# A gated cross-attention block with a quantized feed-forward: another order of the first two batches and of the steps after them

## The chip, the cores and the metric

One core of one Trainium2 chip runs the whole program. The time is the device time of one execution in microseconds; three executions of the kernel before took 461.03, 462.75 and 463.26 us. A fourth was recorded by the hardware profiler. Engines: TensorE (PE, its weight loads PEld), VectorE (DVE), ScalarE (ACT), GpSimd (POOL) and SyncE (SP), each with a queue of its own that is worked off in order; they meet through semaphores.

## The reference

Eight batches of 256 tokens with 512 features. Cut to what is computed:

```
x = x + tanh(g_xattn) * mha(layernorm(x), ctx, ctx)           # 16 heads of 32, causal, softmax
x = x + tanh(g_ffn)   * ffn(layernorm(x))

def bit_linear(x, w, b, dim_in):
    x_norm = x / sqrt(mean(x*x) + 1e-6) * dim_in ** -0.5
    scale  = 127 / clip(max(abs(x_norm)), 1e-5)                # per token
    x_q    = clip(round(x_norm * scale), -128, 127) / scale
    w_q    = sign(w) * mean(abs(w))
    return x_q @ w_q.T + b

ffn(x) = bit_linear(gelu(bit_linear(x, w1, b1, 512)), w2, b2, 2048)   # exact gelu
```

## The kernel before

Every engine has a program written out by hand; there is no scheduler, so the order of the calls in the code is the order in which an engine works, and a wait at the head of a queue holds all that stands behind it.

The main loop runs over steps n = 0 to 9. Step n does the attention of batch n, prepares q and k of batch n + 2 and the scores of batch n + 1, and does the feed-forward of batch f = n - 2; y = n - 1 is the batch whose feed-forward input is made in between. So steps 0 and 1 have attention without feed-forward, and steps 8 and 9 feed-forward without attention. A batch has two tiles t of 128 tokens. In the code `after` is n + 2, `attn`, `ffn`, `prep` and `prep2` say which parts a step has.

Attention. q and k are split into half-precision parts (`q_high`, `k_high` on ScalarE, `q_low`, `k_low` on VectorE) and turned by DMA transposes from SP (`turn_qk`, line 326), half the heads at a time. k is scaled by a power of two from its largest value: `k_largest` (VectorE, tile `k_amax`), `spread_k` (TensorE, line 781), `k_largest_all` and `k_scales`. `scores` makes the scores of a head, `row_max` takes their maxima (line 1118; heads 10 and 11 of batch n are made at the start of step n, 0 to 9 during step n - 1), `split_max`, `turn_max` and `spread_max` put the maxima as extra rows into q, `shifted(n, p)` makes the shifted scores of a pair of heads (lines 826, 827), `exp` follows on ScalarE, `mask_probs` on GpSimd (line 523), `times_v` on TensorE (line 840), `keep_oT` on ScalarE, `turn_back` on TensorE and `scale_att` on VectorE. The residual is added by GpSimd (`add_residual`), its last quarter by VectorE (`late_residual`).

Feed-forward. `y_group`, `y_stats`, `y_centre` (tile `w_y`), GpSimd's `gain_of_y` (tile `gain_y`), `y_limit`, `y_round` make the rounded y; GpSimd's `split_dq` splits its inverse scale into three parts (tile `dq_parts`). `turn_y` turns y on TensorE, `up(f, k)` is one of eight pieces of the up projection into the banks `ps_f[0]` and `ps_f[1]`, `gelu` and `square` are ScalarE's, `largest_h` VectorE's, `rms_gain` and `rms_limit` GpSimd's; `round_h` rounds one half of h on VectorE and the other on GpSimd, `move_h` turns it by DMA, `down(f, t, half)` is the down projection of a tile, `keep_down` takes it out of its bank, `finish` adds the residual, `store` writes it.

The weights come in eight pieces of 1 MB (four of w1, four of w2) through four stages that share the memory of h, h_int and hT. `load_weights` starts a piece's DMA from ScalarE's queue; `take_weights` takes the signs on ScalarE and, for the pieces in `summed_by_act`, the sum of the absolute values; `sum_weights` does the sum of the others on VectorE. `add_weights`, `total_mag` and `weight_scales` make the scales, on which TensorE waits at the end of step 1.

## Time and profile before

| | us |
|---|---|
| runs, median (lowest to highest) | 462.75 (461.03 to 463.26) |
| profiled execution | 463.92 |
| its span | 462.20 |
| busy in the span: TensorE | 319.2 (69%) |
| VectorE | 288.1 (62%) |
| ScalarE | 244.0 (53%) |
| GpSimd | 213.5 (46%) |
| mean granted clock of TensorE | 0.874 |

The page lists busy times, groups of instructions and waits. A wait is the idle time of an engine in front of an instruction, with the instruction that released it. The granted clock is a share of TensorE's full 2.4 GHz. Share of the chain that ended last: TensorE 46%, VectorE 22%, GpSimd 10%, "issue" 9%, ScalarE 5%, DMA 4%.

### The profile page before, as it was taken

To read this page: it belongs to the slowest core of one execution; us is meant where nothing else is said; L and a number is where in the kernel's file an instruction comes from. 1 tells how busy PE (TensorE), PEld (TensorE's weight loads), DVE (VectorE), ACT (ScalarE), POOL (GpSimd) and SP (SyncE) were. 2 spreads that over 40 slices of the span, in tenths; PEclk is the share of its full clock that TensorE was granted. 3 is DMA by queue.
4 is the path that set the end of the run, shared out by engine and by line. 5 is a ranking of instruction groups with operands and counts; after the bars stand their busy time and mean duration, and the time that the engine had idled before them with its cause. 6 is when DMAs were issued, how large, how long until landed. Compare 5 with 4: busy or idle time off the path is not lost.

```text
span 462.2 us, 6194 instructions
## 1 busy us (share of the span) xinstructions
PE 319.2 (69%) x1994; PEld 173.1 (37%) x1994; DVE 288.1 (62%) x713; ACT 244.0 (53%) x358; POOL 213.5 (46%) x387
## 2 busy tenths in 40 slices
PE   0053765576856887498938878498839882988695
PEld 0021443353423543255414543264425541543242
DVE  5749468969385665939495756939482838064442
ACT  1925483296463717374743826374835373549550
POOL 6500341242336632756346541765364636556851
PEclk9998597699795989688996989698968997799899
DMA  5999825601642069202942078205720402030424
GB/s 209 376 211 335 167 94 150 124 1 47 144 83 47 2 148 216 47 1 47 216 107 42 17 174 175 48 0 103 171 46 1 70 23 46 1 70 23 93 45 136
DMA packets 112623, 46.85 MB, mean 101 GB/s; under 512 B 103760, under 2 KB 103760, under 8 KB 112080
## 3 DMA queue, kind: packets, MB, share of 16 engines
q1 hardware_dynamic: 109904, 38.07, 38.2%
q10 hardware_dynamic: 2688, 8.39, 4.7%
q8 instruction: 16, 0.26, 0.2%
q14 instruction: 15, 0.12, 0.1%
HBM read 17.05 MB, written 4.19 MB: 46 GB/s over the span
## 4 chain that ended last, share of the span: by engine, by line
PE 46%; DVE 22%; POOL 10%; issue 9%; ACT 5%; DMA 4%; SPq 3%; POOLq 0%; ACTq 0%; DVEq 0%
PE ps_f L917 9%; PE ps_f L894 9%; PE ps_q L840 9%; DVE neg_max L1118 5%; PE ps_s L826 3%; SPq L326 2%; PE ps_f L896 2%; PE ps_f L854 2%; DVE q_src L1071 2%; PE ps_s L806 2%; PE ps_s L803 2%; DMA hT<-h_int 2%; DVE q_stack L1139 2%; POOL pT L523 2%; DMA b_row<-in_b 2%
## 5 line engine op out<-in xcount | busy, mean ns | idle before, releaser
L1118 DVE TENSOR_REDUCE neg_max<-ps_s 128x3 f32<-128x384 f32 x128 | 65.8, 553 | 78.7 <-PE ps_s L806 78.6
L676 ACT ACTIVATE pT<-ps_s,exp_scale 128x768 f32<-128x768 f32 x64 | 57.7, 902 | 97.1 <-PE ps_s L827 96.1
L840 PE MATMUL ps_q<-pT,v_aug 128*64 128x256 f32 (+1 forms) x512 | 69.2, 401 | 29.7 <-POOL pT L523 29.4
L523 POOL TENSOR_SCALAR_AFFINE_SELECT pT<-pT 128x256 f32<-128x256 f32 x128 | 54.7, 453 | 68.9 <-ACT pT L676 67.8
L894 PE MATMUL ps_f<-w_sign,yT 128*128 128x512 f16 x256 | 68.9, 393 | 10.3 <-ACT yT L650 6.2
L662 ACT ACTIVATE h<-ps_f,dq_y 128x512 f32<-128x512 f32 x64 | 42.9, 683 | 29.1 <-PE ps_f L896 28.6
L840 PEld LDWEIGHTS ps_q<-pT,v_aug 128*64 128x64 f32 x512 | 36.6, 161 | 57.9 <-POOL pT L523 34.3
L801 PE MATMUL ps_s<-k_stack,q_stack 96*128 96x128 f16 x128 | 31.1, 243 | 32.0 <-DMA k_stack<-k_src 20.3
L826 PE MATMUL ps_s<-q_stack,k_stack 128*128 128x256 f16 x128 | 34.1, 319 | 22.6 <-ACT pT L676 22.6
L917 PE MATMUL ps_f<-w_sign,hT 128*128 128x512 f16 x192 | 46.9, 394 | 1.0 <-DMA hT<-h_int 1.0
L1227 DVE TENSOR_REDUCE amax_h<-h 128x1 f32<-128x1024 f32 x32 | 38.6, 1212 | 9.6 <-ACT h L662 9.6
L483 POOL TENSOR_TENSOR gain_y<-w_y,minus_half 128x2 f32<-128x2 f32 x8 | 6.5, 819 | 75.5 <-DVE w_y L1185 75.5
L806 PE MATMUL ps_s<-mask,ident_b 128*128 128x256 bf16 x128 | 40.2, 314 | 0.0
L803 PE MATMUL ps_s<-k_stack,q_stack 96*128 96x256 f16 x128 | 39.9, 312 | 0.0
L894 PEld LDWEIGHTS ps_f<-w_sign,yT 128*128 128x128 f16 x256 | 24.8, 101 | 40.2 <-ACT yT L650 9.9
L668 ACT ACTIVATE junk<-h 128x1024 bf16<-128x1024 f32 x32 | 33.7, 1052 | 0.4
L854 PE MATMUL ps_f<-ident_f,oT 128*128 128x128 f32 x128 | 25.4, 293 | 10.0 <-DVE att L1150 7.7
L685 ACT ACTIVATE oT<-ps_q 128x256 f32<-128x256 f32 x64 | 24.4, 384 | 13.2 <-PE ps_q L840 13.2
L534 POOL TENSOR_TENSOR x_mid<-x_in,att 128x256 f32<-128x256 f32 x24 | 17.4, 726 | 28.6 <-DVE att L1150 28.6
L801 PEld LDWEIGHTS ps_s<-k_stack,q_stack 96*128 96x128 f16 x128 | 13.6, 106 | 44.0 <-issue 30.8
L1146 DVE RECIPROCAL inv_sum<-ps_f 128x8 f32<-128x8 f32 x32 | 6.5, 204 | 37.1 <-PE ps_f L854 37.1
L827 PE MATMUL ps_s<-q_stack,k_stack 128*128 128x128 f16 x128 | 29.5, 249 | 0.0
(136 smaller groups left out, 620.7 us busy)
## 6 DMA issues: line engine op xcount, KB each, us to landing
x_in<-in_x SPq DMA_DIRECT2D x8, 512.0 KB, 3.4
v_in<-in_ctx SPq DMA_DIRECT2D x8, 512.0 KB, 4.6
out_y<-y_out SPq DMA_DIRECT2D x16, 256.0 KB, 2.3
h<-in_w1T ACTq DMA_DIRECT2D x2, 1024.0 KB, 11.7
h<-in_w2T ACTq DMA_DIRECT2D x2, 1024.0 KB, 6.4
h_int<-in_w1T ACTq DMA_DIRECT2D x1, 1024.0 KB, 13.9
hT<-in_w1T ACTq DMA_DIRECT2D x1, 1024.0 KB, 15.9
h_int<-in_w2T ACTq DMA_DIRECT2D x1, 1024.0 KB, 5.3
```

Source lines behind the costliest of these rows:

```text
L523: last = pool.affine_select(out=diag, in_=diag, pattern=[[0, 2], [1, P]], compare_op=ALU.is_ge, fill=0.0, base=0, channel_multiplier=-1)
L662: act.activation(h[t][:, part * 512:(part + 1) * 512], ps_f[k % 2][:, :], ACT.Gelu, scale=dq_y[f % 2][:, t:t + 1]).then_inc(gelu_done, 1)
L676: act.activation(pT[p % 4][:], ps_s[0][:, :, 0:CAUSAL], ACT.Exp, scale=exp_scale[n % 2][:]).then_inc(exp_done, 1)
L801: pe.matmul(s[:, 0:P], q[:, 0:P], k[:, 0:P], start=True, stop=False, skip_group_check=True)
L803: pe.matmul(s[:, P:CAUSAL], q[:, P:S], k[:, 0:S], start=False, stop=False, skip_group_check=True)
L806: pe.matmul(diag, ident_b[:], mask[:, None, :].to_broadcast((P, 2, P)), start=False, stop=True, skip_group_check=True).then_inc(scores_rea ...
L826: pe.matmul(s[:, 0:S], k[:, 0:P], q[:, 0:S], start=True, stop=True)
L840: last = pe.matmul(ps_q[p % 2][2 * HD * j:2 * HD * (j + 1), 0, queries], v_aug[:, k, 2 * p + j, :], pT[p % 4][:, j, keys], start=k == 0, s ...
L894: pe.matmul(ps_f[k % 2][:, :], yT[:, c, t, :], w1_sign[:, c, cols], start=c == 0, stop=False)
L917: last = pe.matmul(bank, hT[t][:, i, :], w2_sign[:, i, :], start=False, stop=i == NI - 1)
L1118: dve.tensor_reduce(neg_max[:, :, ORDER[i]], score_bank(i)[:, 0:CAUSAL].rearrange("p (s k) -> p s k", k=P), AX.X, ALU.max, negate=True).th ...
L1227: dve.tensor_reduce(amax_h[:, t, half:half + 1], h[t][:, cols], AX.X, ALU.max, apply_absolute_value=True).then_inc(amax_h_ready, 1)
```

## The change

At the start only weight pieces 0 and 1 are loaded; 2 and 3 follow when the keys of batch 0 are turned, the others one by one. ScalarE also sums piece 3. In step 0, `spread_k(2)`, q and k of batch 2 and `split_b1` move to later places, and VectorE's part of step 0 is written out on its own. In the other steps VectorE makes y between the row maxima of heads 10 to 15 and takes `k_largest` there too; the first row maxima of the next batch come before `round_h`; `k_low` comes after the last residual. GpSimd does `gain_of_y` and `split_dq` early and `finish` of tile 1 last before the mask. On TensorE `turn_y` comes right after the scores of heads 10 and 11, and the down projection of tile 1 stands in two halves between pieces of the up projection, in a bank of its own (`ps_q[1]`). `store` and `move_h` of the two tiles alternate on SP. The diff, shown eight spaces to the left:

```diff
...
 
+def down_bank(f, t):
+
+    if f >= alone:
+        return ps_s[f - alone][:, t, :]
+    return ps_q[1][:].rearrange("p a b -> p (a b)") if t else ps_f[0][:, :]
+
 
...
         if 1 <= f <= alone:
-            for t in range(NT):
-                store(f - 1, t)
+            store(f - 1, 0)
         if f >= 0:
-            for t in range(NT):
-                move_h(f, t)
+            move_h(f, 0)
+        if 1 <= f <= alone:
+            store(f - 1, 1)
+        if f >= 0:
+            move_h(f, 1)
     for f in (alone, last_attn):
...
             copy_v(n)
-        if 1 <= f <= alone:
-            finish(f - 1, 1)
-        if ffn:
-            add_b2(f)
         if 0 <= y < B:
...
         if ffn:
+            add_b2(f)
+        if 1 <= y < B:
+            split_dq(y)
+        if ffn:
             rms_gain(f, 0)
...
             rms_back(f, 0)
-        if 1 <= y < B:
-            split_dq(y)
+        if 1 <= f <= alone:
+            finish(f - 1, 1)
         if ffn and not attn:
...
 
-    summed_by_act = (0, 1, 2, 4, 7)
+    summed_by_act = (0, 1, 2, 3, 4, 7)
 
...
     act.wait_ge(v_loaded[0], 16)
-    for piece in range(WB):
-        load_weights(piece)
+    load_weights(0)
+    load_weights(1)
     act.wait_ge(small_loaded, 64)
...
         act.wait_ge(out_stored[t], 16 * (f + CREDIT))
-        act.activation(y_out[t][:], ps_f[0][:, :], ACT.Copy,
+        act.activation(y_out[t][:], down_bank(f, t), ACT.Copy,
                        scale=dq_h[f % 2][:, t:t + 1]).then_inc(down_kept, 1)
...
     take_weights(0)
-    take_weights(1)
     q_high(1)
     k_high(1)
+    for stacked in k_stacked[0]:
+        act.wait_ge(stacked, STACKED)
+    load_weights(2)
+    load_weights(3)
+    take_weights(1)
     load_weights(4)
-    load_weights(5)
-    take_weights(2)
-    load_weights(6)
 
...
         if ffn:
-            if 1 <= f <= alone:
-                keep_down(f - 1, 1)
             for t in range(NT):
...
             gelu(f, 4)
+            if 1 <= f <= alone:
+                keep_down(f - 1, 1)
             gelu(f, 5)
-            if not attn:
-                square(f, 1, 0)
+            square(f, 1, 0)
             gelu(f, 6)
...
             exp(n, 2)
-            if ffn:
-                square(f, 1, 0)
             keep_oT(n, 0)
...
             if n == 0:
-                take_weights(3)
-                load_weights(7)
+                load_weights(5)
             if n == 1:
...
             keep_oT(n, 2)
-            if after < B:
+            if n and after < B:
                 q_high(after)
...
             keep_oT(n, 3)
+            if n == 0:
+                take_weights(2)
             if n == 1:
...
             keep_oT(n, 4)
-            if after < B:
+            if n and after < B:
                 k_high(after)
...
         if n == 0:
+            q_high(2)
+            k_high(2)
+            take_weights(3)
+            load_weights(6)
             take_weights(4)
+            load_weights(7)
         if n == 1:
...
         pe.wait_ge(k_amax_ready, n + 1)
-        if n >= 3:
-            pe.wait_ge(oT_ready, PAIRS * (n - 2))
-        elif n >= 1:
+        if n >= 2:
+            pe.wait_ge(oT_ready, PAIRS * max(n - 2, 1))
+        elif n == 1:
             pe.wait_ge(k_top_ready, n)
...
             pe.wait_ge(v_ready, n + 1)
-            pe.wait_ge(k_top_ready, min(n + 3, B))
+            pe.wait_ge(k_top_ready, min(n + 3, B) if n else 2)
+        if p == 1 and n >= 3:
+            pe.wait_ge(down_kept, NT * (n - 2) + CREDIT)
         if p >= 2 or n:
...
             pe.wait_ge(bias_ready, f)
+            pe.wait_ge(down_kept, NT * alone + CREDIT)
         else:
...
             elif f:
-                pe.wait_ge(down_kept, NT * f + CREDIT)
+                pe.wait_ge(down_kept, NT * f - 1 + CREDIT)
         elif k == 1:
...
 
-    def down_bank(f, t):
-
-        return ps_f[0][:, :] if f < alone else ps_s[f - alone][:, t, :]
-
     def down(f, t, half):
...
             else:
-                pe.wait_ge(down_kept, NT * f + 1 + CREDIT)
+                pe.wait_ge(bias_ready, f + 2)
             pe.matmul(bank, offset[:], w2_part[:], start=True, stop=False)
...
     spread_k(0)
-    for i in range(HALF):
-        scores(0, i)
+    scores(0, 0)
+    scores(0, 1)
     spread_k(1)
-    for i in range(HALF, AHEAD):
+    for i in range(2, AHEAD):
         scores(0, i)
...
             scores(n, 11)
-        if 1 <= f <= alone:
-            down(f - 1, 1, 0)
-            down(f - 1, 1, 1)
+        if ffn:
+            for t in range(NT):
+                turn_y(f, t)
         if attn:
...
         if ffn:
-            for t in range(NT):
-                turn_y(f, t)
             for k in range(3):
                 up(f, k)
+        if 1 <= f <= alone:
+            down(f - 1, 1, 0)
         if attn:
...
             up(f, 4)
+            if 1 <= f <= alone:
+                down(f - 1, 1, 1)
             up(f, 5)
...
             up(f, 6)
-        if n + 2 < B:
+        if n and n + 2 < B:
             spread_k(n + 2)
...
                 scores(1, i)
+            spread_k(2)
         if n == 1:
...
     k_largest(1)
-    split_b1()
-    row_max(0, *range(HALF))
+    row_max(0, 0, 1)
     k_largest_all(1)
     k_scales(1)
-    row_max(0, 8, 9)
+    row_max(0, *range(2, AHEAD))
 
...
         if attn:
-            row_max(n, 10, 11, 12, 13, 14, 15)
+            row_max(n, 10, 11)
+        if 0 <= y < B:
+            y_stats(y, y_group(y, 3))
+            y_centre(y)
+        if attn:
+            row_max(n, 12, 13)
+        if 0 <= y < B:
+            y_limit(y)
+            y_round(y)
+            if y:
+                scale_y(y)
+        if n and prep2:
+            k_largest(after)
+        if attn:
+            row_max(n, 14, 15)
             split_max(n)
...
             scale_exp(n + 1)
-        if 0 <= y < B:
-            sums = y_group(y, 3)
+        if ffn:
+            largest_h(f, 0, 0)
         if attn:
...
             k_low(1)
-            sum_weights(3)
-        if prep2:
-            k_largest(after)
-        if ffn:
-            largest_h(f, 0, 0)
-        if 0 <= y < B:
-            y_stats(y, sums)
-            y_centre(y)
+            stats1(2)
+            split_b1()
+            scale_att(0, 0)
+            norm1(2)
+            y_group(0, 0)
+            row_max(1, 0, 1)
+            scale_att(0, 1)
+            k_largest(2)
+            row_max(1, 2, 3)
+            scale_att(0, 2)
+            y_group(0, 1)
+            row_max(1, 4, 5)
+            scale_att(0, 3)
+            late_residual(0, 3)
+            row_max(1, 6, 7, 8, 9)
+            k_largest_all(2)
+            k_scales(2)
+            q_low(2)
+            y_group(0, 2)
+            k_low(2)
+            continue
         if ffn:
...
             k_largest_all(after)
-        if 0 <= y < B:
-            y_limit(y)
-            y_round(y)
-            if y:
-                scale_y(y)
+        if ffn:
+            largest_h(f, 1, 0)
+        if n and prep:
+            row_max(n + 1, 0, 1)
         if ffn:
...
                 finish(alone, 0)
-            largest_h(f, 1, 0)
         if not attn:
...
             continue
-        if prep2:
-            stats1(after)
         if ffn:
             largest_h(f, 1, 1)
+        if prep2:
+            stats1(after)
         if n and prep:
-            row_max(n + 1, 0, 1)
+            row_max(n + 1, 2, 3)
         if prep2:
...
             k_scales(after)
-        if n and prep:
-            row_max(n + 1, 2, 3)
         scale_att(n, 0)
...
             q_low(after)
-        if n == 0:
-            row_max(1, 0, 1)
         scale_att(n, 1)
-        if n == 0:
-            row_max(1, 2, 3)
-        elif prep:
+        if prep:
             row_max(n + 1, 6, 7)
-        if n == 1:
-            sum_weights(5)
         if ffn:
             round_h(f, 1)
-        if n == 0:
-            row_max(1, 4, 5)
-        elif prep:
+        if prep:
             row_max(n + 1, 8, 9)
-        y_group(n, 1)
-        if prep2:
-            k_low(after)
         scale_att(n, 2)
+        y_group(n, 1)
         scale_att(n, 3)
         late_residual(n, 3)
+        if prep2:
+            k_low(after)
         y_group(n, 2)
-        if n == 0:
-            row_max(1, 6, 7, 8, 9)
         if n == 1:
+            sum_weights(5)
             sum_weights(6)
```

On GpSimd, in step 3, from the copy of v to the first masks, before (`y_out` is `finish`, `b_gated` is `add_b2`, `inv_dq` begins `split_dq`, `h_int` is `round_h`, `pT` is the mask):

```order
L443 TENSOR_SCALAR v_aug<-v_in,tanhs 128x32x32
L507 TENSOR_TENSOR y_out<-y_out,x_mid 128x512
L514 TENSOR_TENSOR x_mid<-x_mid,b_gated 128x1024
L483 TENSOR_TENSOR gain_y<-w_y,minus_half 128x2
L450 TENSOR_SCALAR w_h<-ssq 128x1
...
L478 TENSOR_SCALAR h_int<-h,qs_h 128x1024
L470 TENSOR_SCALAR dq_h<-lim_h,w_scale 128x1
L492 TENSOR_SCALAR inv_dq<-inv_y,inv_w 128x2
...
L523 AFFINE_SELECT pT<-pT 128x2x128 x4
```

and in the change:

```order
L451 TENSOR_SCALAR v_aug<-v_in,tanhs 128x32x32
L491 TENSOR_TENSOR gain_y<-w_y,minus_half 128x2
L522 TENSOR_TENSOR x_mid<-x_mid,b_gated 128x1024
L500 TENSOR_SCALAR inv_dq<-inv_y,inv_w 128x2
...
L458 TENSOR_SCALAR w_h<-ssq 128x1
...
L486 TENSOR_SCALAR h_int<-h,qs_h 128x1024
L478 TENSOR_SCALAR dq_h<-lim_h,w_scale 128x1
L515 TENSOR_TENSOR y_out<-y_out,x_mid 128x512
L531 AFFINE_SELECT pT<-pT 128x2x128 x4
```

`gain_y` and `inv_dq` moved to the front, `finish` of tile 1 from the front to the place right before the masks.

On VectorE, at the start of step 2, before (`neg_max` are the row maxima, `max_hl` the split maxima, `q_stack` their copies, `amax_h` is `largest_h`):

```order
L1118 TENSOR_REDUCE neg_max<-ps_s 128x3 x6
L1125 TENSOR_TENSOR neg_max<-neg_max 128x16
...
L1167 BN_STATS bn_y<-x_mid 128x6 x2
...
L1139 COPY q_stack<-maxT 32x3072
L1079 TENSOR_REDUCE k_amax<-v_in 128x1
L1227 TENSOR_REDUCE amax_h<-h 128x1
L1176 BN_AGGR mv_y<-bn_y 128x2 x2
L1178 TENSOR_REDUCE end_y<-ends_y 128x4
L1185 TENSOR_SCALAR w_y<-mv_y 128x2
```

and in the change:

```order
L1132 TENSOR_REDUCE neg_max<-ps_s 128x3 x2
L1181 BN_STATS bn_y<-x_mid 128x6 x2
...
L1199 TENSOR_SCALAR w_y<-mv_y 128x2
...
L1132 TENSOR_REDUCE neg_max<-ps_s 128x3 x2
L1216 TENSOR_SCALAR lim_y<-amax_y,gain_y 128x1 x2
...
L1093 TENSOR_REDUCE k_amax<-v_in 128x1
L1132 TENSOR_REDUCE neg_max<-ps_s 128x3 x2
L1139 TENSOR_TENSOR neg_max<-neg_max 128x16
```

All of y and `k_amax` moved from behind the copies of the maxima to a place ahead of the last two row maxima.

On VectorE, in step 0, after the copies of the maxima of batch 0, before (`q_src` and `k_src` are the low parts of batch 1, `mag_part` the sum of piece 3, `bn_q` the statistics of batch 2):

```order
L1071 TENSOR_TENSOR q_src<-xn,q_src 128x16x32 x2
L1109 SCALAR_TENSOR_TENSOR k_src<-v_in,k_scale,k_src 128x16x32 x2
L1251 TENSOR_REDUCE mag_part<-hT 128x1
L1079 TENSOR_REDUCE k_amax<-v_in 128x1
L1085 TENSOR_REDUCE k_top<-ps_q 128x1
L1049 BN_STATS bn_q<-x_in 128x6 x2
```

and in the change:

```order
L1085 TENSOR_TENSOR q_src<-xn,q_src 128x16x32 x2
L1123 SCALAR_TENSOR_TENSOR k_src<-v_in,k_scale,k_src 128x16x32 x2
L1063 BN_STATS bn_q<-x_in 128x6 x2
...
L1160 RECIPROCAL inv_sum<-ps_f 128x8
L1164 TENSOR_TENSOR att<-ps_f,inv_sum 128x2x128
...
L1093 TENSOR_REDUCE k_amax<-v_in 128x1
```

The sum of piece 3 is gone from VectorE, and `k_amax` of batch 2 now stands behind attention of batch 0.

## Rows read from the trace of the kernel before

**Rows 1.** Windows by half step: length, busy PE, PEld, DVE, ACT, POOL, clock, DMA.

```profile
0.00:116.33 116.33, 56.44 (x377) 32.69 (x377) 83.20 (x200) 60.72 (x69) 34.82 (x68) 0.87 0.62 170
116.33:142.54 26.21, 16.11 (x85) 7.87 (x86) 17.41 (x46) 13.20 (x19) 11.82 (x24) 0.78 0.58 118
142.54:166.31 23.77, 20.27 (x146) 12.27 (x147) 14.49 (x36) 14.21 (x23) 13.13 (x27) 0.86 0.14 27
217.56:244.70 27.14, 17.05 (x104) 8.71 (x102) 19.80 (x52) 13.76 (x20) 13.48 (x22) 0.92 0.70 153
244.70:268.52 23.82, 20.32 (x145) 12.19 (x146) 14.49 (x36) 14.21 (x23) 13.06 (x27) 0.86 0.14 26
319.92:345.73 25.81, 17.55 (x103) 9.07 (x100) 18.18 (x47) 13.77 (x20) 13.28 (x22) 0.88 0.58 121
345.73:365.43 19.70, 18.97 (x145) 11.57 (x146) 8.45 (x23) 10.36 (x19) 10.97 (x25) 0.90 0.13 24
365.43:392.45 27.02, 16.35 (x97) 8.11 (x94) 17.18 (x44) 13.76 (x20) 13.28 (x22) 0.90 0.24 42
392.45:411.16 18.71, 17.32 (x122) 9.88 (x122) 5.19 (x15) 10.37 (x19) 11.33 (x25) 0.87 0.16 31
411.16:462.20 51.04, 39.34 (x187) 17.20 (x184) 21.84 (x43) 23.71 (x40) 26.70 (x43) 0.97 0.31 73
```

**Rows 2.** Waits of the whole span: microseconds in total, times, longest.

```profile
PE ps_q L840 <- POOL pT L523: 29.4, 9, 5.8
...
PE ps_q L781 <- DVE k_amax L1079: 24.9, 7, 7.7
...
PE ps_s L801 <- DMA k_stack<-k_src: 20.3, 1, 20.3
```

**Rows 3.** Timeline of SP's queue at the start: start, length, what.

```profile
13.04 8.61 SPq L326 DMA_TRANSPOSE q_stack<-q_src  x2
21.75 4.21 SPq L326 DMA_TRANSPOSE k_stack<-k_src  x2
...
42.87 3.15 SPq L326 DMA_TRANSPOSE q_stack<-q_src  x2
46.11 2.63 SPq L326 DMA_TRANSPOSE k_stack<-k_src  x2
```

**Rows 4.** Window between the first exps of batches 0 and 1, as rows 1.

```profile
49.30:86.50 37.20, 23.31 (x163) 13.67 (x163) 25.68 (x70) 18.96 (x25) 11.24 (x22) 0.78 0.59 137
```

**Rows 5.** Timeline of VectorE: the sum of weight piece 3, and a `k_low`.

```profile
44.68 2.28 DVE L1251 TENSOR_REDUCE mag_part<-hT 128x1 f32<-128x2048 f32 x1
...
214.97 1.41 DVE L1109 SCALAR_TENSOR_TENSOR k_src<-v_in,k_scale,k_src 128x512 f16<-128x512 f32 x2
```

**Rows 6.** Timeline of TensorE in step 4.

```profile
218.34 3.62 PE L917 MATMUL ps_f<-w_sign,hT 128*128 128x512 f16 x16
...
238.95 0.28 PE L826 MATMUL ps_s<-q_stack,k_stack 128*128 128x256 f16 x1 [2.66 <-ACT pT L676]
...
244.70 1.55 PE L840 MATMUL ps_q<-pT,v_aug 128*64 128x256 f32 x8 [4.68 <-POOL pT L523]
```

**Rows 7.** Timeline of GpSimd in step 4.

```profile
222.76 1.26 POOL L507 TENSOR_TENSOR y_out<-y_out,x_mid 128x512 f32<-128x512 f32 x1 [2.50 <-ACT y_out L692]
...
236.30 0.81 POOL L483 TENSOR_TENSOR gain_y<-w_y,minus_half 128x2 f32<-128x2 f32 x1 [9.96 <-DVE w_y L1185]
...
240.50 1.62 POOL L478 TENSOR_SCALAR h_int<-h,qs_h 128x1024 f16<-128x1024 f32 x1 [0.20 <-POOL qs_h L464]
...
243.87 1.50 POOL L523 TENSOR_SCALAR_AFFINE_SELECT pT<-pT 128x256 f32<-128x256 f32 x4
```

**Rows 8.** Windows: VectorE's stretch to the mask, and TensorE after it.

```profile
240.39:244.98 4.59, 0.28 (x2) 0.28 (x4) 4.52 (x8) 0.01 (x1) 4.04 (x11) 0.51 0.60 112
244.70:252.00 7.30, 7.30 (x36) 3.68 (x37) 2.83 (x9) 4.31 (x8) 3.57 (x9) 0.59 0.06 11
```

**Rows 9.** Timeline of TensorE in the tail.

```profile
431.03 0.28 PE L871 MATMUL ps_q<-ident_b,dq_parts 128*9 128x128 bf16 x2 [3.67 <-POOL dq_parts L501]
```

More of the change, by code:

```diff
@@ L541, in _ @@
                     copy_v(n)
-                if 1 <= f <= alone:
-                    finish(f - 1, 1)
+                if 0 <= y < B:
+                    gain_of_y(y)
                 if ffn:
                     add_b2(f)
-                if 0 <= y < B:
-                    gain_of_y(y)
+                if 1 <= y < B:
+                    split_dq(y)
                 if ffn:
@@ L1304, in _ @@
                 if attn:
-                    row_max(n, 10, 11, 12, 13, 14, 15)
+                    row_max(n, 10, 11)
[4 more added lines that the diff above has]
+                    row_max(n, 12, 13)
+                if 0 <= y < B:
+                    y_limit(y)
[6 more added lines that the diff above has]
+                    row_max(n, 14, 15)
                     split_max(n)
@@ L1327, in _ @@
                     k_largest_all(after)
-                if 0 <= y < B:
-                    y_limit(y)
-                    y_round(y)
-                    if y:
-                        scale_y(y)
+                if ffn:
+                    largest_h(f, 1, 0)
+                if n and prep:
+                    row_max(n + 1, 0, 1)
                 if ffn:
@@ L1345, in _ @@
                     continue
+                if ffn:
+                    largest_h(f, 1, 1)
                 if prep2:
                     stats1(after)
-                if ffn:
-                    largest_h(f, 1, 1)
                 if n and prep:
-                    row_max(n + 1, 0, 1)
+                    row_max(n + 1, 2, 3)
                 if prep2:
@@ L1362, in _ @@
                     q_low(after)
-                if n == 0:
-                    row_max(1, 0, 1)
                 scale_att(n, 1)
-                if n == 0:
-                    row_max(1, 2, 3)
-                elif prep:
+                if prep:
                     row_max(n + 1, 6, 7)
+                if ffn:
+                    round_h(f, 1)
+                if prep:
+                    row_max(n + 1, 8, 9)
+                scale_att(n, 2)
+                y_group(n, 1)
+                scale_att(n, 3)
+                late_residual(n, 3)
+                if prep2:
+                    k_low(after)
+                y_group(n, 2)
                 if n == 1:
                     sum_weights(5)
-                if ffn:
-                    round_h(f, 1)
-                if n == 0:
-                    row_max(1, 4, 5)
-                elif prep:
-                    row_max(n + 1, 8, 9)
-                y_group(n, 1)
-                if prep2:
-                    k_low(after)
-                scale_att(n, 2)
-                scale_att(n, 3)
-                late_residual(n, 3)
-                y_group(n, 2)
-                if n == 0:
-                    row_max(1, 6, 7, 8, 9)
-                if n == 1:
                     sum_weights(6)
```

## The prediction

> **What bounds the kernel now.** I read the windows by half step first, then the waits, then the order of time on each engine inside one step. A step n is counted here from the scores of heads 10 and 11 of batch n; its first half ends where the probabilities of batch n meet V for the first time (`times_v(n,0)`), its second half where the next step's scores 10 begin. The profiled execution is 463.92 us, of which 462.20 is span and 1.72 lies around it; the median of the three plain runs is 462.75, 1.17 below it. The start takes 116.33 us, step 2 49.98, step 4 50.96, step 6 45.51, step 7 45.73, the tail 51.04 [rows 1]; steps 3 and 5 follow from the ends of their neighbours (217.56 - 166.31 = 51.25 and 319.92 - 268.52 = 51.40).
>
> No engine is full: in the first half of step 4 TensorE is busy 17.05 of 27.14 us, VectorE 19.80, GpSimd 13.48. In the second half TensorE is busy 20.32 of 23.82 and sets the pace. So it is a chain of waits, and the waits say where. TensorE waits 29.4 us in all for GpSimd's causal mask, up to 5.8 at once, 24.9 us for `k_amax`, up to 7.7, and 20.3 us once for the first keys of batch 0 [rows 2]. The reader is to see in step 4 that the second pair of shifted scores is done soon after 238.95, and that TensorE then stands still 4.68 us until 244.70 [rows 6]. GpSimd is the late one, and why is in its own rows: it stood idle 9.96 us for VectorE's `w_y`, then did `gain_y` at 236.30, the limits, the rounding of h (1.62 us), `split_dq`, and only at 243.87 the mask [rows 7]. It is a queue in order behind one late small operation.
>
> **The change part by part.**
>
> *Start, weights two at a time.* The transposes of the first queries take 8.61 us while four weight pieces stream in, the same pair for batch 1 takes 3.15; the keys' pair takes 4.21 against 2.63 [rows 3]. With two pieces still to come I take the later figures: (8.61 - 3.15) + (4.21 - 2.63) = 7.0 us earlier first scores. Bounds: 0, if the two remaining pieces and x, v of batch 1 hold the transposes as long, and 7.0. The Trainium skill, "DMA: Bandwidth & Descriptors", Specifications, gives 435 GB/s as the ceiling of the DMA engines; two pieces of 1,048 KB less are worth 4.8 us by that, an estimate from the page, and the total below would be 2.2 higher. The rows decide for 7.0, since they hold the transposes themselves.
>
> *Start, `spread_k(2)` to the end of step 0.* Its wait of 7.7 us [rows 2] stands before the first shifted scores; VectorE is then in `sum_weights(3)` (2.28 us) [rows 5] and what precedes it. About 1.1 us of that wait the copies of the maxima need anyway, so 6.6 go. The first exp of batch 0 comes at 49.3 - 7.0 - 6.6 = 35.7.
>
> *Step 0, parts of batch 2 later.* From the first exp of batch 0 to that of batch 1 it was 37.20 us, with VectorE busy 25.68 [rows 4]. Now the low parts of batch 1 (2.7), `k_amax` (1.2), `split_b1` (0.8) and the rounding of y(0) (1.9) fall into this stretch too, and q and k of batch 2 stand in front of the scores 10 to 15 of batch 1: 25.7 + 6.6 = 32.3 busy. VectorE idled 11.5 in it; I keep 8.5, as it must still wait for the attention of batch 0, which now has a 3.8 us weight piece on ScalarE in its middle. 40.8 us, so the first exp of batch 1 is at 76.5, 10.0 earlier than 86.5. With 5 or 12 idle it is 13.5 or 6.5. Sums on ScalarE of piece 3 fall after batch 0's attention, where that engine has nothing else; if that cover goes, they cost 1.9.
>
> *Step 1.* `sum_weights(5)` moves behind the last group of y, into the chain that ends in the weight scale on which TensorE waits: 2.28 us [rows 5], and about 0.7 for `k_low`, now after the last residual. The start gains 10.0 - 3.0 = 7.0 (bounds 3.5 and 10.5, from the idle time).
>
> *Steps 2 to 7, first half.* The down projection of tile 1 (3.62 us for its 16 matmuls) [rows 6] leaves the front of the step for the middle of the up projection and a bank of its own; TensorE does the same work in another order, so this alone gives nothing, but y turns 3.7 us sooner and the DMA of hT, which it once waited for, gets time. What counts is VectorE and GpSimd. VectorE's 19.80 us of the first half contain 4.52 (the stretch 240.39 to 244.98: rounding, two maxima, statistics) that now lie behind the point where GpSimd gets its last input [rows 8]. In front of it 19.80 - 4.52 = 15.3 remain, plus `k_low` with 1.41 [rows 5], which now comes after the last residual, plus some 0.8 of hops and the maxima's turn through TensorE: the largest of h, half 1, is known 17.5 us after the scores 10. `gain_y`, `add_b2` and `split_dq` are done by then, as y is handled before the scores 12. GpSimd still has the second limit, the inverse and the scale (1.5 of the 3.4 us between `gain_y` and the rounding), the rounding itself (1.62), dq (0.3), now also `finish` of tile 1 (1.26) before the mask, and half a microsecond of mask [rows 7]: 17.5 + 5.2 = 22.7, with TensorE's hop 23.0. The other branch, the first exp, was done at 238.95, 21.4 after the scores 10 [rows 6]; without the `k_amax` wait in front of the last up projection (some 1.5 us in a step) and a little more it ends at 19.5. It is earlier, so GpSimd remains the last to come. 23.0 against 27.14 in step 4. Step 2 finds VectorE without the 4 us of leftover work from the step before: 20.0 against 26.21. Steps 6 and 7 have no `k_amax` (1.2): 21.8 against 25.81 and 27.02.
>
> *Second half.* Here TensorE is the bound, with half the clock in front: granted 0.59 on average in 244.70 to 252.00, busy all 7.30 us [rows 8]. At full clock (2.4 GHz) the same work is 7.30 x 0.59 = 4.3, so 3.0 us hang on the clock. The idle stretches before it shrink from 2.66 + 4.68 us [rows 6] to about 2.5 + 2.6; I take half of the 3.0 as regained, and 0.8 for `scale_att(n,2)`, now ahead of `k_low`: 21.5 us in steps 2 to 5. In steps 6 and 7, without new q and k, 19.0 and 18.2 against 19.70 and 18.71. Bounds per half: 24 (nothing gained) and 19.9.
>
> Steps together: step 2 49.98 - 41.5 = 8.5; step 3 51.25 - 44.5 = 6.7; step 4 6.5; step 5 6.9; step 6 45.51 - 40.8 = 4.7; step 7 45.73 - 40.0 = 5.7. Sum 39.0.
>
> *Tail.* The wait of 3.67 us for `dq_parts` at 431.03 [rows 9] goes, since `split_dq` no longer stands behind the rounding; late next is ScalarE with its last squares of batch 6, so I take 3.0, and 0.5 for matmuls at half clock after the gap. 3.5 (1 to 4.5). The largest of half 1 now stands before the rounding of half 0 and delays that by some 2 us in the last batch; cover is the 1.62 us and more that TensorE waits for the last hT.
>
> Sum: 7.0 + 39.0 + 3.5 = 49.5, or 463.9 - 49.5 = 414.4 for an execution like the profiled one, 413.2 for a median run. A sum takes every chain as closed; small waits that no line names are left out, and I add 0.6 us for each of six steps: **417**.
>
> **The rivals.**
>
> *VectorE or hT takes the place of the mask.* The row maxima of batch n+1's first heads now stand before VectorE's rounding of h. They wait for scores that follow the first exp. By my count the rounding ends at 21.7 after the scores 10, hT lands 3.3 later at 25.0, and TensorE is there at 25.6: 0.6 of margin. For it: the margin, and VectorE busy 34 of 51 us, which in 44 would be 78%. Against: it loses no work. If steps give half, 417 + 19.5 = 436.
>
> *The clock stays low.* If the second halves begin at half clock (1.2 GHz) as long as now, 1.5 x 6 = 9 is lost: 426. Never low: 408. The trace has idle of 4.68 followed by a mean clock of 0.59 [rows 6, 8]. The Trainium skill, "TensorE: Matmul & The Clock Gate", HAM oscillation, says that idle stretches between bursts put the array back to half its clock each time round a loop; by that rule, as two idle stretches remain, the time is the 426. The trace agrees that it falls after a gap; no row here shows two short ones.
>
> *The start gives nothing*, because batch 2's parts now hold up the scores of batch 1, or the late weights collide with batch 1's transposes: 424.
>
> *Slower.* One place: y and `k_amax` (some 5.7 us) now stand in VectorE's queue before the maxima 14 and 15, which everything in the attention waits for. `y_limit` waits there for GpSimd's `gain_y`, `k_amax` for v of batch n+2, whose load is issued only after `copy_v(n)`. In before none of this stood in front of the maxima. Each us that they come late costs a us in all six steps; from 49.5 / 6 = 8.3 us per step the change is slower, and with 10 it is 474. Against it: GpSimd stood idle 9.96 us at this place [rows 7].
>
> **How the numbers follow.** The forecast (the sum within some 8 us) 0.50; VectorE or hT 0.16; low clock 0.15; start without gain 0.10; still faster than the sum (clock never low, more idle time closed) 0.04; slower 0.05. The range of the forecast itself is 407 to 426; to hold the time 8 times in 10 it goes to 402 below and 440 above, where the first rival lies. A difference of 0.5%, 2.3 us, is about what a measurement of this kernel can tell from none. Faster by more 0.92, within 0.03, slower 0.05.
>
> **What would show it.** First scores near 21 and first exp of batch 0 near 36; the first exp of batch 1 near 76; scores 10 of batch 2 near 109. In the steps: TensorE's wait for the mask under 3 us each, no wait for `k_amax`, GpSimd's wait for `w_y` early in the step and harmless, steps of 44 to 46 us. It is wrong if steps stay near 50, if TensorE waits for maxima or for `h_moved` in place of the mask, or if the down projection of tile 1 now stops ScalarE.

## The result, and the profile after

The changed kernel takes 425.92 us (median of four executions, 425.38 to 427.48) against 462.36 of the kernel before, measured beside it. The ratio is 0.922 with a 95% interval of 0.918 to 0.926. The forecast was 417 within 402 to 440: right side, inside the range, but 8.9 us too fast. The narrower range that the prediction gave half the chance, 407 to 426, holds it only at its very end, and the sum without the 3.6 us added for unnamed waits, 413.2, is 12.7 too fast.

The profiled execution took 425.45 us, 423.40 of it span, so the two spans differ by 38.80 us. The windows of the changed kernel, cut as in [rows 1] (first half: scores 10 of a batch to its first product with V), have the same columns:

```profile
0.00:109.93 109.93, 56.46 (x377) 31.63 (x377) 81.31 (x199) 62.73 (x71) 35.20 (x68) 0.89 0.69 180
109.93:130.07 20.14, 15.71 (x85) 8.41 (x86) 17.40 (x42) 14.35 (x21) 11.23 (x24) 0.84 0.63 131
130.07:151.02 20.95, 19.36 (x146) 11.68 (x147) 15.28 (x39) 13.27 (x21) 13.48 (x27) 0.90 0.23 40
198.16:223.74 25.58, 17.66 (x102) 9.10 (x101) 23.44 (x52) 15.11 (x22) 13.12 (x21) 0.92 0.66 143
223.74:245.62 21.88, 20.29 (x145) 11.93 (x146) 13.73 (x37) 13.29 (x21) 12.99 (x27) 0.86 0.30 50
291.62:316.08 24.46, 17.56 (x102) 8.99 (x101) 22.22 (x50) 15.11 (x22) 13.12 (x21) 0.91 0.54 109
316.08:336.43 20.35, 20.20 (x145) 11.88 (x146) 8.79 (x24) 9.44 (x17) 11.24 (x26) 0.85 0.26 53
336.43:358.70 22.27, 16.11 (x96) 8.10 (x95) 19.07 (x45) 15.00 (x22) 13.19 (x21) 0.95 0.20 43
358.70:377.07 18.37, 17.11 (x121) 9.80 (x122) 5.19 (x15) 9.44 (x17) 11.78 (x26) 0.88 0.22 48
377.07:423.40 46.33, 37.53 (x184) 16.99 (x184) 23.91 (x43) 23.83 (x40) 25.37 (x42) 1.00 0.38 81
```

The reader is to see VectorE, the third busy time: in the first half of step 4 it is busy 23.44 of 25.58 us, where it was 19.80 of 27.14 [rows 1]. Laid beside the forecast (steps 3 and 5 from the neighbours' ends, 151.02 to 198.16 and 245.62 to 291.62):

| | before | forecast | after | saved, forecast | saved, measured |
|---|---|---|---|---|---|
| start | 116.33 | 109.3 | 109.93 | 7.0 | 6.40 |
| step 2 | 49.98 | 41.5 | 41.09 | 8.5 | 8.89 |
| step 3 | 51.25 | 44.5 | 47.14 | 6.7 | 4.11 |
| step 4 | 50.96 | 44.5 | 47.46 | 6.5 | 3.50 |
| step 5 | 51.40 | 44.5 | 46.00 | 6.9 | 5.40 |
| step 6 | 45.51 | 40.8 | 44.81 | 4.7 | 0.70 |
| step 7 | 45.73 | 40.0 | 40.64 | 5.7 | 5.09 |
| tail | 51.04 | 47.5 | 46.33 | 3.5 | 4.71 |

The waits of the changed kernel (microseconds in total, times, longest), to set against [rows 2]:

```profile
PE ps_s L824 <- DVE max_hl L1145: 18.8, 7, 7.1
...
PE ps_s L813 <- DMA k_stack<-k_src: 15.7, 1, 15.7
...
PE ps_q L854 <- POOL pT L531: 14.8, 10, 3.0
...
PE ps_q L793 <- DVE k_amax L1093: 7.2, 1, 7.2
```

The mask holds TensorE for 14.8 us in place of 29.4, never over 3.0. The wait for `k_amax` is left only at the very start. New is the first row, which was 2.6 us before: the maxima of a batch now come late, from VectorE, whose share of the chain that ended last went from 22% to 40%. Its longest wait, 7.1 us, lies in step 1, where y and `k_amax` stand in VectorE's queue ahead of the last maxima and no operation is unusually long; the forecast has that in its 40.8 us. In steps 3 to 5 it is 2.6 us each. Why is in the order of time, here VectorE in steps 1 and 3, with TensorE's turn of the maxima (start, length, what):

```profile
70.73 0.16 DVE L1208 TENSOR_TENSOR amax_y<-end_y 128x2 f32<-128x2 f32 x1
...
152.40 2.26 DVE L1123 SCALAR_TENSOR_TENSOR k_src<-v_in,k_scale,k_src 128x512 f16<-128x512 f32 x2
...
158.03 0.17 DVE L1199 TENSOR_SCALAR w_y<-mv_y 128x2 f32<-128x2 f32 x1
...
159.16 2.34 DVE L1208 TENSOR_TENSOR amax_y<-end_y 128x2 f32<-128x2 f32 x1
161.42 1.01 DVE L1132 TENSOR_REDUCE neg_max<-ps_s 128x3 f32<-128x384 f32 x2
...
166.87 0.28 PE L824 MATMUL ps_s<-ident_h,max_hl 128*32 128x128 f16 x2 [2.59 <-DVE max_hl L1145]
...
169.69 1.22 DVE L1241 TENSOR_REDUCE amax_h<-h 128x1 f32<-128x1024 f32 x1
```

and GpSimd in step 3:

```profile
152.18 1.29 POOL L451 TENSOR_SCALAR v_aug<-v_in,tanhs 128x1024 f32<-128x1024 f32 x1
158.28 0.87 POOL L491 TENSOR_TENSOR gain_y<-w_y,minus_half 128x2 f32<-128x2 f32 x1 [4.82 <-DVE w_y L1199]
159.12 2.35 POOL L522 TENSOR_TENSOR x_mid<-x_mid,b_gated 128x1024 f32<-128x1024 f32 x1
...
172.66 1.13 POOL L486 TENSOR_SCALAR h_int<-h,qs_h 128x1024 f16<-128x1024 f32 x1 [0.20 <-POOL qs_h L472]
173.87 0.27 POOL L478 TENSOR_SCALAR dq_h<-lim_h,w_scale 128x1 f32<-128x1 f32 x1
174.10 1.26 POOL L515 TENSOR_TENSOR y_out<-y_out,x_mid 128x512 f32<-128x512 f32 x1
175.32 1.95 POOL L531 TENSOR_SCALAR_AFFINE_SELECT pT<-pT 128x256 f32<-128x256 f32 x4
```

`amax_y` works on two numbers per partition. In step 1, where GpSimd has no `add_b2`, it takes 0.16 us; in step 3 it begins 0.04 us after that addition and ends with it (161.50 and 161.47), 2.34 us long. The page counts this as busy time and not as a wait. Eight `amax_y` took 1.3 us before and 16.5 now, which is 15.2 of the 16.9 us by which VectorE's busy time grew (288.1 to 305.0). `k_low` (tile `k_src`) shows 2.26 us beside GpSimd's copy of v, where it had 1.41 [rows 5].

### The profile page after: what moved, and what is told of

Its sections match the earlier page's. It is cut to its first block, busy times and chain, and to the rows that moved or that the text cites. A ratio compares the mean times of both kernels' runs of the same rounds, so it can differ in the third digit from the quotient of the medians.

```text
span 423.4 us, 6175 instructions
## 1 busy us (share of the span) xinstructions
PE 311.8 (74%) x1980; PEld 169.8 (40%) x1994; DVE 305.0 (72%) x712; ACT 248.2 (59%) x360; POOL 213.3 (50%) x387
## 4 chain that ended last, share of the span: by engine, by line
DVE 40%; PE 32%; POOL 10%; issue 6%; ACT 6%; DMA 3%; SPq 2%; ACTq 0%; POOLq 0%; DVEq 0%
PE ps_q L854 10%; DVE neg_max L1132 8%; PE ps_f L928 5%; PE ps_s L838 3%; DVE amax_y L1208 3%; DVE amax_h L1241 3%; POOL pT L531 3%; DVE k_src L1123 3%; PE ps_f L909 3%; DVE bn_y L1181 2%; POOL h_int L486 2%; ACT pT L684 2%; DVE ends_y L1183 2%; DVE ends_y L1182 2%; PE ps_f L868 2%
## 5 line engine op out<-in xcount | busy, mean ns | idle before, releaser
L531 POOL TENSOR_SCALAR_AFFINE_SELECT pT<-pT 128x256 f32<-128x256 f32 x128 | 57.7, 477 | 58.8 <-ACT pT L684 57.6
L854 PE MATMUL ps_q<-pT,v_aug 128*64 128x256 f32 (+1 forms) x512 | 66.0, 386 | 15.0 <-POOL pT L531 14.8
L909 PE MATMUL ps_f<-w_sign,yT 128*128 128x512 f16 x256 | 66.0, 380 | 6.2 <-ACT yT L658 5.6
L854 PEld LDWEIGHTS ps_q<-pT,v_aug 128*64 128x64 f32 x512 | 35.4, 156 | 42.3 <-POOL pT L531 21.1
L838 PEld LDWEIGHTS ps_s<-q_stack,k_stack 128*128 128x128 f16 x128 | 13.7, 107 | 38.3 <-ACT pT L684 25.0
```

Of the source, the lines that this page charges most:

```text
L531: last = pool.affine_select(out=diag, in_=diag, pattern=[[0, 2], [1, P]], compare_op=ALU.is_ge, fill=0.0, base=0, channel_multiplier=-1)
L838: pe.matmul(s[:, 0:S], k[:, 0:P], q[:, 0:S], start=True, stop=True)
L854: last = pe.matmul(ps_q[p % 2][2 * HD * j:2 * HD * (j + 1), 0, queries], v_aug[:, k, 2 * p + j, :], pT[p % 4][:, j, keys], start=k == 0, s ...
L909: pe.matmul(ps_f[k % 2][:, :], yT[:, c, t, :], w1_sign[:, c, cols], start=c == 0, stop=False)
```

## The experiments

Theory: VectorE is held while GpSimd's addition runs, 2.2 us a step on the path to the mask. Rivals: VectorE's queue is simply too full, or (rival two of the prediction) the clock took the time.

**e1, `add_b2` elsewhere.**

```
             if 0 <= y < B:
                 gain_of_y(y)
-            if ffn:
-                add_b2(f)
...
                 mask_probs(n, 1)
+                add_b2(f, 0)
...
                     rms_back(f, 1)
+                    add_b2(f, 1)
```

> The changed kernel with GpSimd's add_b2 taken out from behind gain_of_y and put, tile by tile, into the second half of the step (behind the masks of pair 1 and behind the second limits). Theory 1: in the changed kernel VectorE's amax_y, an operation on 128x2 numbers, takes 2.34 us in seven steps because it starts just after GpSimd's add_b2 of 2.35 us and is held until that ends; 2.2 us in each of steps 2 to 7 then lie on the path to the mask. amax_y goes to about 0.16 us, the first halves of steps 3 to 5 from 25.6 to 23.4, time 425.9 - 6 x 2.2 = 413 us. Theory 2: VectorE's queue is simply too full there and amax_y is long for a reason of its own; then amax_y stays at 2.3 us and the time at 424 to 427. Theory 3: the other branch (ScalarE's exp) is right behind, or the add now holds masks up: amax_y falls, but the time stays above 420.

413.4 us (412.15 to 415.94). VectorE in step 3 with TensorE's turn of the maxima, then the first product with V:

```profile
157.96 0.16 DVE L1211 TENSOR_TENSOR amax_y<-end_y 128x2 f32<-128x2 f32 x1
158.04 1.02 DVE L1135 TENSOR_REDUCE neg_max<-ps_s 128x3 f32<-128x384 f32 x2
...
163.51 0.29 PE L827 MATMUL ps_s<-ident_h,max_hl 128*32 128x128 f16 x2 [0.41 <-DVE max_hl L1148]
...
166.32 1.22 DVE L1244 TENSOR_REDUCE amax_h<-h 128x1 f32<-128x1024 f32 x1
...
173.24 1.55 PE L857 MATMUL ps_q<-pT,v_aug 128*64 128x256 f32 x8 [2.19 <-POOL pT L531]
```

TensorE's wait for the maxima falls from 2.59 to 0.41 us, and the first half of steps 3 and 4 is 23.41 us, 2.17 less, as the theory said; the six first halves together are 11.4 us shorter. In step 7 it is 22.12 for 22.27: there the hold was not on the path, for in e1 VectorE waits 2.08 us for the turned maxima, which stand in TensorE's queue behind the down projection and a piece of the up projection. The same addition, in two pieces and at another time of the step, is worth 12.5 us.

**e2, the same addition left in place, `amax_y` with one operand.**

```
-order.mark(dve.tensor_tensor(amax_y[:], end_y[:, 0], end_y[:, 1], ALU.max))
+order.mark(dve.tensor_reduce(amax_y[:], end_y[:].rearrange("p a t -> p t a"), AX.X, ALU.max))
```

> The changed kernel with amax_y made by a reduction over one operand instead of the maximum of two operands; add_b2 stays where it is. Theory 1 in its narrow form: VectorE is held beside GpSimd's add only where it reads two operands from SBUF (other reductions beside GpSimd's work keep their time in the trace). Then amax_y takes about 0.2 us, the maxima of heads 12 and 13 come 2.2 us sooner, and the next operation that can be held, lim_y or qs_y, ends it: a gain of 1 us per step (420) if it is held, 2.2 us per step (413) if not. Theory 2: every operation that follows w_y there is late whatever its form: amax_y or what comes next takes the 2.3 us, 425 to 427.

416.19 us (415.34 to 416.96). VectorE and GpSimd in step 3:

```profile
158.36 2.35 POOL L522 TENSOR_TENSOR x_mid<-x_mid,b_gated 128x1024 f32<-128x1024 f32 x1
158.39 0.16 DVE L1208 TENSOR_REDUCE amax_y<-end_y 128x2 f32<-128x4 f32 x1
158.46 1.01 DVE L1132 TENSOR_REDUCE neg_max<-ps_s 128x3 f32<-128x384 f32 x2
159.39 0.33 DVE L1217 TENSOR_SCALAR lim_y<-amax_y,gain_y 128x1 f32<-128x1 f32 x2
159.75 0.17 DVE L1220 RECIPROCAL inv_y<-lim_y 128x2 f32<-128x2 f32 x1
159.95 0.77 DVE L1230 SCALAR_TENSOR_TENSOR qs_y<-gain_y,inv_y 128x2 f32<-128x2 f32 x1
```

Four operations pass beside the same addition unharmed. `lim_y` also lists two tiles, but takes `gain_y` as a single number per partition. The first that again reads two whole operands from SBUF, `qs_y`, is held until the addition ends (160.71 and 160.72); in the changed kernel, where no addition runs beside it, it takes 0.16 us. So what counts is the form of the operation beside the addition, and a full queue, of VectorE or of GpSimd, is out as the reason, since the order of both is unchanged. The first halves of steps 3 to 5 are 24.03, between the two sizes that theory 1 gave.

**e3, TensorE kept busy.** `fill(k)` issues k matmuls of 128x512 into a free bank, the first of them behind a wait until that bank has been emptied; nothing reads them.

```
+                fill(9)
                 turn_max(n)
...
             shifted(n, 0)
+            fill(11)
             shifted(n, 1)
             next_scores(0)
+            fill(9)
```

> The changed kernel with idle stretches of TensorE filled by matmuls whose result nothing reads (128x512, 0.21 us each at full clock): 9 ahead of turn_max, 11 between the first two pairs of shifted scores, 9 ahead of the first product with V, in steps 2 to 7. Theory: the granted clock falls in these stretches and stays at 0.50 until 5 to 6 us into the second half, so that the products with V of pairs 0 to 2 start 7.76 us apart instead of about 5. With the gaps filled the clock stays at 1.00 there and each step saves 2 to 2.7 us: 410 to 414. Rival: the second half is paced there by exp and masks; the clock rises, the time stays at 423 to 427. Third: the filling overruns the gaps or the clock does not mind it: 426 to 432.

419.69 us (418.80 to 421.76). The window 176.60 to 183.00 after the first product of step 3, first in the changed kernel:

```profile
176.60:183.00 6.40, 6.40 (x31) 3.26 (x32) 2.06 (x6) 3.39 (x6) 3.75 (x9) 0.56 0.80 125
```

and with the filling:

```profile
176.60:183.00 6.40, 5.85 (x47) 3.54 (x49) 3.38 (x9) 3.28 (x6) 4.42 (x11) 1.00 0.55 123
```

The granted clock is 1.00 in place of 0.56, and the second halves of steps 2 to 4 fall from 20.95, 21.56 and 21.88 to 19.3, 1.7 to 2.6 each. Step 6 wins 1.0, step 5 nothing (20.66 for 20.42). The filling overran its gaps in steps 2 and 7, whose first halves grew by 1.4 and 1.8. So the time lies between theory and rival.

**e4, four weight pieces at once, as before.**

```
-            load_weights(0)
-            load_weights(1)
+            for piece in range(WB):
+                load_weights(piece)
```

(with the later loads of pieces 2 and 3 left out).

> The changed kernel with four weight pieces loaded at once at the start, as in the kernel before, in place of two and two. Theory: the transposes of the first queries and keys take 8.6 and 4.2 us again instead of 5.6 and 2.6, first scores near 28 instead of 23.4, and the 4.7 us go through to the end: 430 to 431. Rival: later stretches of the start (weights of w2, sums) absorb it: 426 to 427.

429.66 us (428.33 to 431.74), 3.7 more. SP's first transposes in this kernel:

```profile
14.23 8.46 SPq L332 DMA_TRANSPOSE q_stack<-q_src  x2
22.78 4.20 SPq L332 DMA_TRANSPOSE k_stack<-k_src  x2
```

and in the changed kernel:

```profile
12.99 5.61 SPq L332 DMA_TRANSPOSE q_stack<-q_src  x2
18.70 2.64 SPq L332 DMA_TRANSPOSE k_stack<-k_src  x2
```

The theory holds in the main: 4.4 us of the transposes hang on the two pieces. They also start 1.24 us later here; first scores come at 29.16 us for 23.42, 5.74 later, scores 10 of batch 2 4.87 later, and the span ends 4.59 later, so a small part is absorbed on the way. All four executions lie above the slowest of the changed kernel, though the intervals of the two ratios (0.922 to 0.935 and 0.918 to 0.926) overlap a little.

**e5, `k_low` back in its old place.**

```
+                y_group(n, 1)
+                if prep2:
+                    k_low(after)
                 scale_att(n, 2)
-                y_group(n, 1)
                 scale_att(n, 3)
                 late_residual(n, 3)
-                if prep2:
-                    k_low(after)
```

> The changed kernel with VectorE's k_low put back ahead of scale_att(n,2). The second halves of steps 3 and 4 became 2.0 to 2.3 us shorter though the clock there is as low as before (0.56 against 0.59), so the clock did not give it. Theory 1: k_low's place gave it, since TensorE no longer waits 1.98 us for scale_att; back in its old place the second halves of steps 2 to 5 are 2.0 longer, and the next first halves lose the 2.26 us that k_low now takes at their head: the two cancel, 424 to 428. Theory 2: the second halves are shorter for another reason; they stay, and the first halves win 1.4 to 2.3 each: 417 to 420. Theory 3: the first halves do not win, since something else is as late: 433 to 435.

427.17 us (425.09 to 428.14). VectorE and TensorE at the end of step 2:

```profile
151.22 1.40 DVE L1123 SCALAR_TENSOR_TENSOR k_src<-v_in,k_scale,k_src 128x512 f16<-128x512 f32 x2
...
153.35 1.01 PE L868 MATMUL ps_f<-ident_f,oT 128*128 128x128 f32 x4 [1.98 <-DVE att L1164]
```

Theory 1: the second halves of steps 2 to 5 grow to between 22.6 and 23.8, the first halves of steps 3 to 5 shrink from 25.58 to between 23.3 and 23.7. This part of the change moved about 2 us from one half to the other and gave nothing that these runs can tell: the intervals of the two ratios overlap (0.920 to 0.930 and 0.918 to 0.926).

**e6, the mask ahead of the rounding**, on top of e1.

```
                 rms_limit(f, 0)
+                mask_probs(n, 0)
                 round_h(f, 0)
...
-                finish(f - 1, 1)
...
-                mask_probs(n, 0)
                 mask_probs(n, 1)
+                finish(f - 1, 1)
```

(for the steps that have both attention and feed-forward).

> The kernel with add_b2 in the second half (413.4 us), and GpSimd's mask of pair 0 ahead of the rounding of h, that of pair 1 behind it, and finish of tile 1 behind both masks. Theory 1: there TensorE still waits 2.19 us for the first mask, which stands behind the rounding (1.13), its scale (0.27) and finish (1.26); with these 2.7 us out of the way the first halves of steps 2 to 6 are 2 to 2.5 shorter: 401 to 404. Rival: the rounding, now 1 us later, makes TensorE wait for hT in the second half, or exp is as late as the mask: 409 to 414.

407.98 us (405.74 to 411.31), between the two. The first halves lose 1.9 to 2.3 us (21.15, 21.13 and 21.02 in steps 3 to 5), but the second halves of steps 2 to 5, which lie between 20.8 and 22.8 in e1, are now all 23.0 to 23.1. In step 3 the granted clock is 0.50 in 192.00 to 195.00, and the product of pair 6 takes 1.55 us there instead of 0.87; in step 4 TensorE waits 1.22 us for hT.

**e7, e1 and filling only where the gaps are.**

> The kernel with add_b2 in the second half (413.4 us) and TensorE's idle stretches filled: 11 matmuls of 0.21 us whose result nothing reads between the first two shifted pairs in steps 2 to 6, and 9 ahead of the first product with V in steps 3 to 6. Theory: as in the fill experiment the clock stays at 1.00 and the second halves fall from 20.8 to 22.8 to 19.3, 2.3 us in four steps and 1.5 in step 2, without its overruns in steps 2 and 7: 402 to 405. Rival: what the clock gave was only the slack of GpSimd's late mask and ends elsewhere: 410 to 414.

408.90 us (407.81 to 410.66). The second halves of steps 4 to 6 are 19.3, those of steps 2 and 3 are 21.21 and 20.75 (21.31 and 21.79 in e1): 4.5 us of the 8 to 11 expected, a little more than the rival allows. In step 2 the granted clock is 1.00 in the whole second half, and TensorE waits 1.46 us for hT; in step 3 it falls once more late in the half (0.88 on average in 178.00 to 192.50). Why it falls there stays open.

**e8, all parts together**, with `k_largest` behind the maxima of h.

> All together: add_b2 in the second half, mask of pair 0 ahead of the rounding and finish behind the masks, k_largest behind the maxima of h with spread_k behind the second shifted pair, and 11 filling matmuls between the first two shifted pairs in steps 2 to 6. If the parts add: 413.4 - 10 (mask) - 9 (clock) - 4 x 1.1 (k_largest) = 390. If ScalarE's exp of pair 0 sets the first half, which then cannot be under about 20.5 us: 397 to 401. If hT or the maxima of the next batch come late: above 403.

405.63 us (404.15 to 406.47), the lowest median of the study, with e9's beside it. The parts do not add, and what they give beyond e6 is open: the intervals of the two ratios overlap (0.874 to 0.883 and 0.877 to 0.888). TensorE in step 3:

```profile
172.02 0.87 PE L869 MATMUL ps_q<-pT,v_aug 128*64 128x256 f32 x8 [0.59 <-DVE k_top L1118]
...
173.85 0.87 PE L869 MATMUL ps_q<-pT,v_aug 128*64 128x256 f32 x8 [0.52 <-POOL pT L531]
...
176.87 1.90 PE L943 MATMUL ps_f<-w_sign,hT 128*128 128x512 f16 x8 [1.49 <-DMA hT<-h_int]
```

The first halves stop at 20.5, as the second case said: exp of pair 0 ends at 170.21, its mask follows, and `k_top`, moved back, holds TensorE another 0.59 us. The rounding, now behind the mask, comes back as a wait for hT, and with it the time is that of the third case.

**e9, the rounding on VectorE ahead of `k_top` and the next maxima**, on top of e8, and **e10, the same without filling.**

> The kernel of all parts together (405.6 us) with VectorE's rounding of h ahead of k_top and of the first row maxima of the next batch. There TensorE waits 1.49 us for hT in the second half, VectorE idles 1.12 us for k_top while the scale of h is known, and the rounding starts 2.3 us later than it could. Theory: the wait for hT goes, 1.2 to 1.5 us in steps 2 to 5: 399.5 to 401. Rival: hT's other half, rounded by GpSimd behind the mask, is as late, or the second mask takes the place: 403 to 406.

> The same without the 11 filling matmuls between the first two shifted pairs. Theory: TensorE idles 2.7 us there again, the clock falls to 0.50 until well into the second half, and each of steps 2 to 6 is 1.5 to 2 longer: 407 to 411. Rival: with the mask earlier the stretch at half clock lies where TensorE has slack: within 2 us of the kernel with filling.

e9: 405.69 us (403.19 to 407.86), no gain. The wait for hT is gone (the down projection starts at 175.31 without one), but the second half of step 3 is 22.80 us for 21.56. Its end on TensorE, and the window after it:

```profile
184.56 0.87 PE L869 MATMUL ps_q<-pT,v_aug 128*64 128x256 f32 x8 [1.26 <-POOL pT L531]
```

```profile
191.00:195.00 4.00, 4.00 (x25) 2.15 (x22) 2.26 (x8) 0.77 (x2) 1.92 (x3) 0.58 0.70 131
```

A later mask is late in its place, and the clock falls at the end of the step: the rival held. e10: 407.79 us (406.15 to 409.53). The 2.1 us for the filling lie at the low end of its theory and just outside its rival, and the intervals of the two ratios (0.8705 to 0.8793 and 0.8773 to 0.8844) overlap, so the medians decide neither. In the profiled executions steps 2 to 6 take 206.9 us in e10 and 208.5 in e9: there the filling gives nothing, and the 1.5 to 2 us per step of the theory are not seen.

## Why the prediction was right, and where it was not

*The path of the first half: right in kind, 2.6 us short in each of steps 3 to 6.* The step that failed is the sentence "the largest of h, half 1, is known 17.5 us after the scores 10", with "`gain_y`, `add_b2` and `split_dq` are done by then" behind it. In step 3 it is known at 170.91, 19.89 after 151.02. Of these 2.4 us, 2.2 are the held `amax_y`: in e1 it is known at 167.54, 17.71 after 149.83. `k_low` took 2.26 us where 1.41 was priced, and other terms were shorter by most of that. The rest of the chain stood as forecast: limits, rounding, dq, `finish` and mask last, first half 25.58 where 23.0 was said. `add_b2` was costed on GpSimd alone, where it is hidden; what VectorE does beside it was not looked at. Step 2 came to its 20.0 (20.14) with the hold in it, as other terms were shorter there; without the hold, in e1, it is 17.97. All first halves together are 11.0 us over the forecast, the second halves 0.3. The 3.6 us added for small waits that no line names covered a part of the hold; that was luck.

The Trainium skill, "SBUF — State Buffer", SBUF: two separate sides, states the rule that spoke against this change: VectorE and GpSimd share one pair of ports as an exclusive lock, and an operation of VectorE with two operands in SBUF is blocked until a GpSimd operation that reads SBUF and began first has ended. The trace agrees (2.34 us beside 2.35). Under Who interferes with whom the page says that on trn2 reductions never contend; e2 agrees (0.16 us beside the same addition).

*Second halves: right sum, wrong parts.* 21.5 was forecast for steps 2 to 5; 20.95, 21.56, 21.88 and 20.42 came. But the forecast took 1.5 us for a better clock and 0.8 for `scale_att` ahead of `k_low`. The clock got no better: in step 4 it is 0.57 in the 7.30 us after the first product with V, against 0.59 [rows 8], and the products of pairs 0 and 2 start 8.08 us apart (223.74 to 231.82) against 7.98. The place of `k_low` gave the 2.0 (the wait of 1.98 us in e5) and took as much from the next first half. In step 6 the half is 20.35 for 19.0, at a mean clock of 0.85 where it had 0.90 [rows 1]; with the filling of e3 it is 19.3.

*Rival one did not come.* Outside the tail TensorE does not wait for hT in the changed kernel. But one of the prediction's own signs of being wrong did come: TensorE waits longer for the maxima (18.8 us) than for the mask (14.8).

*Rival two has the right number for the wrong reason.* "The clock stays low" gave 426, and the clock did stay low. But its 9 us do not follow from the sum: the forecast second halves are 8.6 us shorter than before, 3.2 of them for `scale_att`, so that 5.4 hung on the clock, which gives 422. Nor did the 9 us show in the second halves, where it put them; the time went to the hold. e1, with 413.40 us, is at the sum (413.2) at much the same low clock (0.913 mean in the whole run, 0.907 in the changed kernel). The Trainium skill, "TensorE: Matmul & The Clock Gate", HAM oscillation, describes the fall after idle stretches in each turn of a loop; the trace agrees, with gaps of 2.59, 2.67 and 2.19 us in step 3 and a granted clock of 0.50 in 172.00 to 182.00, and e3 shows that filling them brings the clock back.

*Rival four named the place, not the cause.* It feared that y in VectorE's queue before the last maxima would wait for `gain_y`. `lim_y` does not wait for it; what stood there was held by the addition right behind `gain_y`.

*Start: 6.4 for 7.0.* First scores came at 23.42, not near 21: the weights gave 4.67, not 7.0, since two pieces still slow the transposes of q (5.61 against 3.15 [rows 3]). The Trainium skill's 4.8 ("DMA: Bandwidth & Descriptors", Specifications) was nearer than the rows chosen. The measured 4.67 agrees with that number; no run here shows that this ceiling is what sets it. From first scores to the first exp it is 14.23 us for 21.21, 6.98 for the forecast 6.6. From there to the first exp of batch 1 (78.23) it is 40.58 for 40.8. Step 1 lost 1.9, not 3.0.

*Tail: 4.7 for 3.5*; the wait for `dq_parts` [rows 9] is gone.

## What to carry to other kernels

When work of GpSimd is moved, look at what VectorE does in the same microseconds: a tiny operation with two operands in SBUF can stand for the whole of a GpSimd operation, and the profile books it as busy, so an instruction whose mean jumped while its shape did not is the sign. A forecast whose sum fits may rest on parts that do not; check each term against its own rows. And once a wait goes, price the next one before adding up gains: of some 23 us expected on top of e1, 8 came.

## What the runs showed of the hardware

A VectorE maximum over 128x2 numbers took 0.16 us alone and 2.34 us beside a GpSimd addition of 2.35 us; a reduction to the same numbers took 0.16 us beside it, and the two-operand `qs_y` that followed 0.77. A pair of DMA transposes took 8.46 us beside four streaming weight pieces, 5.61 beside two; the same pair for batch 1 took 3.15 [rows 3]. The granted clock was 0.56 in the 6.4 us after a step's short idle stretches and 1.00 in the same 6.4 us when matmuls without a reader filled these stretches.
